# A perceiver block on one core: context, weights and biases given by channel, keys ahead of values, and half of the first four expert pairs run ahead with transposed router logits

### What is the reference?

```python
# x (32, 32, 256), ctx_1024 (32, 257, 256)
# 1: cross attention, 16 heads of 16
q = heads(layernorm(x) @ wq.T + bq)
k = heads(ctx_1024 @ wk.T + bk)
v = heads(ctx_1024 @ wv.T + bv)
x = x + merge(softmax(q @ k.T / 4) @ v) @ wo.T + bo
# 2: self attention, 16 heads of 64
q, k, v = split(layernorm(x) @ qkv_w + qkv_b)
q, k = rope(q, k)
x = x + merge(softmax(q @ k.T / 8) @ v) @ out_w + out_b
# 3: mixture of experts
y = layernorm(x)
p = softmax(y @ router_w + router_b)                 # 64 experts
tw, ti = top_k(p, 8); tw = tw / tw.sum()
routed = sum(cw[e] * (silu(y @ w1[e] + b1[e]) @ w2[e] + b2[e]) for e in range(64))   # hidden 64
shared = sum(silu(y @ sw1[i] + sb1[i]) @ sw2[i] + sb2[i] for i in range(2))          # hidden 512
x = x + routed + shared
```

### What was edited?

- The host hands over the context transposed per batch (`keys_t`, channels on partitions), its last rows (`last_t`), the four weights transposed and the biases as columns. TensorE's transposes of all of these are gone; ScalarE and VectorE split from SBUF and no longer from PSUM, into two context buffers each.
- In a step of stage 1 keys come ahead of values. ScalarE does `ctx_hi(b + 2)` at the start of its step, ahead of the exponentials; VectorE does `ctx_lo(b + 2)` after the normalising, ahead of its half of `probs_t`. The last key is copied by ScalarE.
- Layernorm's root is exp(-0.5 ln(v)) on ScalarE, in the same table set as the softmax's Exp.
- GpSimd makes the bias rotation over steps 20 to 31 (before: 24 to 31), and its wide value bias has its own buffers and does not wait for the last keys.
- In the first token half hidden layers 0 to 3 and the outputs of 0 and 1 run ahead, between the last parts of stage 2; the SiLU table is loaded in between.
- The router's 48 matmuls of 64 columns become 12 of 512 columns into a transposed result, copied to SBUF and transposed back by 4 transposes.

```diff
-LN_STEPS = 7
+LN_STEPS = 6
+HIDDEN = ((0, 0), (1, 0), (2, 0), (3, 0), (0, 1), (1, 1), (2, 1), (3, 1))
...
-        cT_hi = sb("cT_hi", [P, KD, KC * P], F32R, stack=x1)
-        cT_lo = sb("cT_lo", [P, KD, KC * P], F32R, stack=x1)
+        cT_hi = [sb(f"cT_hi{i}", [P, KD, KC * P], F32R, stack=x1) for i in range(2)]
+        cT_lo = [sb(f"cT_lo{i}", [P, KD, KC * P], F32R, stack=x1) for i in range(2)]
...
+            def load_ctx(b, par):
+                sp.dma_start(c_raw[par][:], a["keys_t"][bass.ds(b, 1)].rearrange("o p k s -> p (o k) s")).then_inc(c_in[par], 16)
+
+            load_x(0)
+            load_w(WK)
+            sp.dma_start(cl[:], a["last_t"]).then_inc(s["cl_in"], 16)
+            load_ctx(0, 0)
             load_w(WQ)
             load_w(WV)
...
-            for j in (6, 7):
+            piece = 0
+            for j in (5, 6, 7):
                 for r in range(4):
                     step(j, r, last=(j * 4 + r == B - 1))
-                    rotate_bias((j - 6) * 4 + r)
-
-            pool.wait_ge(s["k_ps"], B)
-            pool.wait_ge(s["bcol_ready"], 1)
+                    if r != 1 and piece < 2 * QKC * CH // WC // 2:
+                        rotate_bias(piece)
+                        piece += 1
+
+            pool.wait_ge(s["bias_in"], 16)
...
# ScalarE
+                nc.scalar.activation(lnv[:, lo:hi], vare[:, lo:hi], ACT.Ln).then_inc(s["ln_ready"], 1)
+                act.wait_ge(s["ln_ready"], norms[0])
+                nc.scalar.activation(rstd0[:, lo:hi], lnv[:, lo:hi], ACT.Exp, scale=-0.5).then_inc(s["std_ready"], 1)
...
-            def step(b, par, first=False, last=False, ctx=True):
+            def step(b, par, pair, first=False, last=False, ctx=True):
+                if ctx and not last:
+                    ctx_hi(b + 2, par, pair)
                 softmax(b, par, first)
...
+                if not last:
+                    keys(b + 1)
+                    values(b + 1, 1 - par)
...
-                    values(b + 1, 1 - par)
-                    keys(b + 1)
-                    if ctx:
-                        ctx_hi(b + 2)
                 probs_t(b)
...
+            nc.scalar.preload_act_table_set(SILU_SET)
+            early_half(0, 0)
+            early_half(1, 0)
+            nc.scalar.preload_act_table_set(EXP_SET)
+            mixed_hi(TT - 1, (5, 7))
...
# VectorE
                 normalise(b, par, first)
                 if not last:
-                    last_key(b + 1)
+                    if ctx:
+                        ctx_lo(b + 2, par)
                     probs_t(b)
-                    if ctx:
-                        ctx_lo(b + 2)
...
# TensorE
-            def weight_t(w):
-                pe.wait_ge(w_in[w], 16)
-                for k in range(KD):
-                    for o in range(KD):
-                        ins = nc.tensor.transpose(ps[:, W_BANK[w], k * D + o * P:k * D + (o + 1) * P], w_raw[:, w, o, k * P:(k + 1) * P], ident[:])
-                ins.then_inc(s["wT_ps"], 1)
...
-            def ctx_t(par, pair):
-
-                pe.wait_ge(c_in[par], 16 * (pair + 1))
-                for k in range(KD):
-                    for c in range(KC):
-                        ins = nc.tensor.transpose(ps[:, WORK, (k * KC + c) * P:(k * KC + c + 1) * P],
-                                                  c_raw[par][:, c, k * P:(k + 1) * P], ident[:])
-                ins.then_inc(s["cT_ps"], 1)
...
-                    values(b + 1)
-                    keys(b + 1)
-                    if ctx:
-                        pe.wait_ge(s["v_ready"], b + 2)
-                        ctx_t(par, pair)
+                    keys(b + 1, 1 - par)
+                    values(b + 1, 1 - par)
...
-            def logits(t):
...
+            def logits():
+                for c in range(KD):
+                    for n, (w, x) in enumerate(((rw_hi, xT_hi), (rw_hi, xT_lo), (rw_lo, xT_hi))):
+                        for i in range(2):
+                            ins = nc.tensor.matmul(ps[0:E, LTB[i]], w[:, c], x[:, c, i * HT:(i + 1) * HT],
+                                                   start=c == 0 and n == 0, stop=c == KD - 1 and n == 2)
+                ins.then_inc(s["lgT_ps"], 1)
+
+            def logits_t():
+                pe.wait_ge(s["lgT_ready"], 1)
+                for t in range(TT // 2):
+                    ins = nc.tensor.transpose(ps[:, LGB, t * P:(t + 1) * P], lgT[:, t * P:(t + 1) * P], ident[:])
+                ins.then_inc(s["lg_ps"], 1)
...
             hidden_half(1, 1, 0)
             head_out(TT - 2, 1)
-            pe.wait_ge(s["rw_ready"], 1)
-            for t in range(TT // 2 - 1):
-                logits(t)
-            head_mix(TT - 1, 1, False, 4)
+            pe.wait_ge(s["silu_done"], 1)
+            pe.wait_ge(s["w1_ready"], 3)
+            hidden_half(0, 2, 0)
+            head_mix(TT - 1, 1, False, (5, 7))
...
+            pe.wait_ge(s["w2_ready"], 1)
+            out_half(0, 0, 0, first=True).then_inc(s["y_half"], 1)
+            pe.wait_ge(s["x2_ready"], TT - 1)
+            head_out(TT - 1, 1)
             stream_t(2)
             stream_t(3)
...
+            out_half(1, 1, 0).then_inc(s["y_half"], 1)
             stream_t(4)
             stream_t(5)
...
+            hidden_half(1, 3, 0)
             pe.wait_ge(s["x3T_ready"], len(X3))
             pe.wait_ge(s["x2_ready"], TT)
             hidden_half(0, 0, 1)
             hidden_half(1, 1, 1)
-            logits(TT - 1).then_inc(s["lg_ps"], 1)
+            pe.wait_ge(s["rw_ready"], 1)
+            logits()
```

More of the change, by code:

```diff
@@ L108, in perceiver @@
         vl = sb("vl", [P, KD, B], stack=x1)
-        c_raw = [sb(f"c_raw{i}", [P, KC, D], stack=x1) for i in range(2)]
-        cT_hi = sb("cT_hi", [P, KD, KC * P], F32R, stack=x1)
-        cT_lo = sb("cT_lo", [P, KD, KC * P], F32R, stack=x1)
+        cl = sb("cl", [P, KD, B], stack=x1)
+        c_raw = [sb(f"c_raw{i}", [P, KD, KC * P], stack=x1) for i in range(2)]
+        cT_hi = [sb(f"cT_hi{i}", [P, KD, KC * P], F32R, stack=x1) for i in range(2)]
+        cT_lo = [sb(f"cT_lo{i}", [P, KD, KC * P], F32R, stack=x1) for i in range(2)]
         kT = sb("kT", [P, KD, SK + 1], stack=x1)
@@ L128, in perceiver @@
         wraw = [sb(f"wraw{i}", [P, WC], stack=x1) for i in range(4)]
+        bva_hi, bva_lo = ([sb(f"bva_{n}{i}", [P, 4, P], F32R, stack=x1)[:] for i in range(2)] for n in ("hi", "lo"))
         x1.close()
@@ L184, in perceiver @@
         cwb = [sb(f"cwb{i}", [P, T], stack=x3) for i in range(RING)]
+        h_hi = [wqkv_hi[:, 0, (i + 1) * T:(i + 2) * T] for i in range(2)]
+        h_lo = [wqkv_lo[:, 0, (i + 1) * T:(i + 2) * T] for i in range(2)]
+        yT = sb("yT", [P, KD, T], stack=x3)
+        lgT = yT[:, 0, 0:HT]
+        sb("behind_x2", [P, 4552], stack=x3)
         hid = [sb(f"hid{i}", [P, T], stack=x3) for i in range(2)]
-        h_hi = [sb(f"h_hi{i}", [P, T], F32R, stack=x3) for i in range(2)]
-        h_lo = [sb(f"h_lo{i}", [P, T], F32R, stack=x3) for i in range(2)]
-        yT = sb("yT", [P, KD, T], stack=x3)
         x3.close()
@@ L607, in softmax, with last_rows @@
                                          accum_out=sums[par][:, g:g + 1]).then_inc(s["probs_ready"], 1)
+            def last_rows(dst, bias, n):
+                act.wait_ge(s["kl_ps"], n + 1)
+                for m in range(KD):
+                    ins = nc.scalar.activation(dst[:, m], ps[:, 3 + 3 * n, m * B:(m + 1) * B], ACT.Identity, bias=bias[:, m:m + 1])
+                ins.then_inc(s["kl_ready"], 1)
+                act.wait_ge(s["kl_ready"], n + 1)
             def probs_t(b):
@@ L635, in _ @@
+            ctx_hi(0, 0, 0)
             weight_hi(WQ)
+            weight_hi(WV)
+            act.wait_ge(s["bias_in"], 16)
+            act.wait_ge(s["k_zero"], 1)
+            last_rows(kl, bk, 0)
             stream_half(0)
             stream_half(1)
[L638 to L643, removed]
@@ L644, in _ @@
-            act.wait_ge(s["bcol_ready"], 1)
+            keys(0)
+            ctx_hi(1, 1, 0)
+            norm_std(TT // 2, TT)
             queries(0)
             queries(1)
-            norm_std(TT // 2, TT)
-            act.wait_ge(s["ncl_ready"], 1)
-            ctx_hi(0)
-            load_table(ACT.Exp)
-            act.wait_ge(s["kl_ps"], 1)
-            act.wait_ge(s["k_zero"], 1)
-            for dst, bias, n in ((kl, bk, 0), (vl, bv, KD)):
-                for m in range(KD):
-                    ins = nc.scalar.activation(dst[:, m], ps[:, 3, (n + m) * B:(n + m + 1) * B], ACT.Identity, bias=bias[:, m:m + 1])
@@ L656, in _ @@
-            ins.then_inc(s["kl_ready"], 1)
-            act.wait_ge(s["kl_ready"], 1)
-            keys(0)
             values(0, 0)
-            stream_half(2)
-            stream_half(3)
             weight_hi(WO)
-            ctx_hi(1)
-            step(0, 0, first=True)
-            with act.Fori(0, B // 2 - 2) as i:
-                step(i * 2 + 1, 1)
-                step(i * 2 + 2, 0)
-            step(B - 3, 1)
```

(151 more changed lines are left out.)

304 lines of the change are left out of this document (134 added, 170 removed).

### What does the profiler show before the change?

One profiled execution on the slowest core, in us unless ns is written; L12 is line 12 of the kernel. 1 busy time (PEld: TensorE's weight loads), 2 busy tenths in 40 slices (PEclk: granted clock), 3 DMA queues, 4 the chain that ended last, 5 costly groups with the idle time before them and its releaser, 6 DMA issues.

```text
span 651.7 us, 13316 instructions
## 1 busy us (share of the span) xinstructions
PE 619.0 (95%) x4260; PEld 525.3 (81%) x4260; DVE 494.7 (76%) x899; ACT 336.6 (52%) x780; POOL 404.5 (62%) x425
## 2 busy tenths in 40 slices
PE   4999999999999978799999988999999999999997
PEld 4888888888888867688888876888888888888884
DVE  6588888888888876977887778556677777777773
ACT  3666676666666640433344456464444444444441
POOL 2376756565769894455555783047777777777950
PEclk9899999999999998989999998899999999999999
DMA  6212112212112001100000001002975555656501
GB/s 216 106 50 72 49 53 67 72 50 72 49 48 72 16 0 46 36 1 2 1 0 1 17 1 49 0 18 66 213 175 139 143 138 142 145 145 145 129 2 64
DMA packets 37821, 45.78 MB, mean 70 GB/s; under 512 B 6218, under 2 KB 29348, under 8 KB 37668
## 3 DMA queue, kind: packets, MB, share of 16 engines
q1 hardware_dynamic: 37796, 45.46, 26.2%
HBM read 44.14 MB, written 1.31 MB: 70 GB/s over the span
## 4 chain that ended last, share of the span: by engine, by line
PE 78%; DVE 10%; ACT 4%; POOL 4%; issue 2%; DMA 1%; DVEq 0%; SPq 0%; ACTq 0%; POOLq 0%
PE ps L1229 20%; PE ps L1230 19%; PE ps L1231 19%; PE ps L1297 5%; PE ps L1309 4%; PE ps L1324 4%; ACT sc L691 2%; PE ps L1266 2%; PE ps L1445 2%; PE ps L1455 2%; DVE rsin L984 1%; DVE rcos L979 1%; POOL probs L411 1%; DVE oT_lo L1020 1%; DMA w_raw<-in_L_xattn_wq 1%
## 5 line engine op out<-in xcount | busy, mean ns | idle before, releaser
L502 POOL TENSOR_TENSOR w_hi<-w_raw,ones 128x256 fp32r<-128x256 f32 x80 | 76.2, 952 | 72.5 <-PE ps L1231 72.5
L1159 DVE TENSOR_TENSOR h_lo<-hid,h_hi 128x512 fp32r<-128x512 f32 x80 | 72.4, 945 | 62.5 <-ACT h_hi L783 62.5
L411 POOL TENSOR_TENSOR probs<-probs,rsum 128x512 f32<-128x512 f32 x32 | 48.4, 1511 | 64.7 <-DVE rsum L886 64.7
L783 ACT ACTIVATE h_hi<-hid 128x512 fp32r<-128x512 f32 x80 | 46.3, 624 | 81.0 <-PE ps L1231 78.6
L504 POOL TENSOR_TENSOR w_lo<-w_raw,w_hi 128x256 fp32r<-128x256 f32 x80 | 83.6, 1046 | 6.3
L606 ACT ACTIVATE probs<-ps,nmax 128x257 f32<-128x257 f32 x128 | 59.0, 474 | 36.8 <-DVE nmax L873 36.8
L1175 DVE TENSOR_TENSOR hid<-hid,cwb 128x512 f32<-128x512 f32 x64 | 71.9, 1160 | 0.8 <-ACT hid L773 0.6
L773 ACT ACTIVATE hid<-ps,hbias 128x512 f32<-128x512 f32 x80 | 54.9, 688 | 33.6 <-PE ps L1231 30.7
L490 POOL TENSOR_TENSOR rot<-rcos,rbias 128x512 f32<-128x512 f32 x28 | 36.0, 1285 | 56.1 <-DVE rcos L979 56.1
L1229 PE MATMUL ps<-xT_hi,w_hi 128*128 128x512 f32 x160 | 63.9, 399 | 3.9 <-ACT sc L691 3.1
L1230 PE MATMUL ps<-xT_lo,w_hi 128*128 128x512 f32 x160 | 63.9, 399 | 0.0
(11 more groups left out here) (215 smaller groups left out, 1766.9 us busy)
## 6 DMA issues: line engine op xcount, KB each, us to landing
cwb<-cw_scratch SPq DMA_DIRECT2D x64, 256.0 KB, 4.0
c_raw<-in_ctx SPq DMA_DIRECT2D x32, 256.0 KB, 2.7
w_raw<-in_L_ffn_w SPq DMA_DIRECT2D x64, 128.0 KB, 3.5
wraw<-in_L_attn_qkv_w SPq DMA_DIRECT2D x24, 128.0 KB, 2.1
w_raw<-in_L_ffn_sw SPq DMA_DIRECT2D x16, 128.0 KB, 2.5
resid<-in_x SPq DMA_DIRECT2D x2, 512.0 KB, 4.0
w_raw<-in_L_attn_qkv_b SPq DMA_DIRECT2D x1, 1024.0 KB, 5.0
wraw<-in_L_attn_out_w SPq DMA_DIRECT2D x8, 128.0 KB, 2.0
```

Of the source, the lines that this page charges most:

```text
L411: nc.gpsimd.tensor_tensor(pair, pair, rsum[:, 0:2].unsqueeze(2).to_broadcast([P, 2, KC * P]), ALU.mult)\
L502: nc.gpsimd.tensor_tensor(hi, raw, one, ALU.mult).then_inc(s["ffn_hi_ready"], 1)
L783: nc.scalar.activation(h_hi[par][:, i * HT:(i + 1) * HT], hid[par][:, i * HT:(i + 1) * HT], ACT.Copy)\
L1159: nc.vector.tensor_tensor(h_lo[par][:, cols], hid[par][:, cols], f32(h_hi[par][:, cols]), ALU.subtract)\
```

### How long did it take before?

| | before |
|---|---|
| median of three runs | 649.34 us |
| profiled execution, its own time | 653.46 us |
| its span | 651.7 us |
| TensorE busy | 619.0 us (95%) |
| VectorE busy | 494.7 us (76%) |
| ScalarE busy | 336.6 us (52%) |
| GpSimd busy | 404.5 us (62%) |
| share of TensorE in the chain that ended last | 78% |
| bytes moved | 45.78 MB, mean 70 GB/s |
| mean granted TensorE clock | 0.983 of full speed |

### What did the forecast say?

The prediction took TensorE to bound all three stages. Gains of 12 + 3 + 2 + 2 + 3 = 22 us off 649.3 us gave 627.3 us, range 617 to 637.

### What happened to the run time?

Change in run time: -3.1%.

The changed kernel took 630.94 us (median of four runs, 629.65 to 631.77) against 649.98 us for the kernel before beside it (four runs, 648.5 to 651.04): ratio 0.9694, 95% interval 0.9671 to 0.9716, so 19.0 us faster. The forecast was 627.3 us, range 617 to 637.

A forecast was written before the change was run, and what follows sets the result against it.

The forecast's parts named there:

- Stage 1: 32 steps of stage 1: four context transposes of 0.44 us gone, 14.1 us, counted as 12 us for the softmax chain.
- Start: Start of the kernel: sixteen weight transposes go, 1.8 us, and keys no longer wait for all of them; 3 us gained.
- Between stages 1 and 2: Between these stages: TensorE's 2.1 us wait for the wide value bias goes; 2 us gained.
- Between stages 2 and 3: Between these stages: shorter router, 2 us, plus hidden halves filling a wait and less time at half clock, 3 us.
- router 2: Between stages 2 and 3: 48 narrow matmuls, 5.3 us, become 12 wide ones and 4 transposes, 3.1 us; 2 us gained.
- filling and clock 3: Between stages 2 and 3: hidden halves partly fill the 3.1 us ScalarE wait, less idling shortens half clock; 3 us gained.
- The steady expert loop is unchanged: Expert loop: no change in its time expected, so it adds nothing to the forecast sum.
- The strongest way to the other side: Stage 1: ScalarE's early high split makes TensorE wait 0.6 us a step, 5 us loss, 653 us total; slower given 0.02.

### Why the prediction held, and which steps of it were off

**The main cause.** The kernel got 19.0 us faster, and the largest part of that is that stage 1's steps got shorter: 30 steps fell from 197.89 to 187.34 us, 10.6 us of the 21.7 us between the two traces. It takes both halves of the change, TensorE's transposes of the context gone and the softmax chain shortened by a new order on the other engines. With four transposes put back on TensorE in every step and all else changed, those 30 steps took 194.20 us and the kernel 638.1 us; with the transposes gone but VectorE's low split of the context back ahead of the softmax's maxima, 195.94 us and 641.7 us; with neither part undone, 187.34 us and 630.9 us. TensorE's own work and the softmax chain were about equally long before, so the change less one of the two gives 2 to 4 us and the whole change 10.6 us. (1.2 us of each of these three gains is put down to the bias rotation on GpSimd, see below, which none of the runs undid. The run with the low split back kept ScalarE's high split ahead of the exponentials; what the missing transposes give in the old order as a whole, no run shows.)

**Stage 1, forecast 12 us, measured 10.6 us (9.4 without a gain from GpSimd that was not forecast): mechanism right, size too high.** The prediction took off 0.44 us of transposes in 32 steps, 14.1 us, and kept 2 us back for a softmax chain with 0.2 us of slack. The step shortened by 0.35 us on average, 0.31 us in the first 25. The softmax chain took back more than was kept for it, in two places. TensorE's transposes of the probabilities take 1.09 us, where with the four context transposes put back they took 0.97: TensorE reaches them sooner and waits half way for GpSimd's normalising, 0.12 us a step. And what was not seen is that VectorE's low split, whose inputs both come from SBUF now, takes 2.13 us instead of 0.88 us beside GpSimd's normalising, so VectorE's copy of the transposed probabilities comes late and the mix starts 1.16 us after the scores instead of 1.07. That the distance is due to the split was shown by moving the split behind the copy: it fell to 1.07 us. But there the split delays the maxima, which costs more. Its place ahead of the copy is the better one. Also not seen: 1.2 us of the 10.6 us come from GpSimd, by the traces alone. In the last five steps before, which took 6.79 us each where the first 25 took 6.56, it was full of the bias rotation, and TensorE waited twice for its normalising, 1.4 us in all; the change spreads the rotation over four more steps, and the last steps after are no longer than the others.

**Start, forecast 3 us, measured 3.2 us.** In line with the forecast: 16 weight transposes are gone, and the first matmul starts at 7.25 us in place of 8.35. The figure is a rough one, though: in five of the other kernels, whose start is all but the same, that stretch took 29.9 to 31.3 us, and 30.9 in the changed kernel.

**Between stages 1 and 2, forecast 2 us, measured 3.7 us: the term was too small.** The wait of 2.1 us for the value bias went, as said. But TensorE had run at 0.62 and 0.53 of full clock for 4 us right behind that wait, 1.7 us lost, and that went with it: none of the seven traces without the wait has a slow clock there. No run put the wait back alone.

**Between stages 2 and 3, forecast 5 us (router 2, filling and clock 3), measured 7.0 us.** The router's 2 us were right: 48 narrow matmuls take 5.28 us and the new form 3.2. The clock was put too low: this stretch lost 4.9 us to it in the trace before and nothing in the trace after, while TensorE's idling hardly fell (4.75 to 4.12 us). Part of that is luck of the one execution: in a kernel with the same work in the same order and 8 unused bytes in memory the clock of this stretch fell to 0.76 and 0.90 over 10 us, 1.7 us lost. With the expert work held back until the last transposes the kernel took 638.1 us, 6.1 us more: TensorE idled 4.3 us more, and the clock dropped to 0.62 and 0.70, up to 3.4 us lost. So running ahead pays by both, the idle time it fills and the clock behind it. The narrow router put back cost 4.7 us, and its stretch took 5.1 us more, of which the matmuls themselves are 2.1. The rest is clock, 1.5 us ahead of them, as in the kernel with the 8 bytes, and 1.5 us right behind them, where the kernel before had half clock too and the six kernels with the wide router had none.

**"The steady expert loop is unchanged": wrong, it lost 2.9 us.** This is the step that failed, and it hid most of the 3.7 us that the two gaps gave above forecast. 1.3 us of it is pace: the hidden layers' matmuls start every 0.233 us instead of 0.228 us. With 8 unused bytes per partition put back where a dropped buffer of 8 bytes had been, the pace was 0.228 us again, the 1.3 us came back, and the kernel took 629.0 us; with 64 bytes it stayed at 0.233 us and 631.1 us. (The two whole times lie within each other's noise; the paces do not.) The other 1.6 us are one stretch at the half clock in the last output (its 12 matmuls took 4.46 us in place of 2.90), which of the six further kernels run three show and three do not; no run says what decides it.

Terms of 3, 12, 2, 5 and 0 became 3.2, 10.6, 3.7, 7.0 and -2.9 (and 0.2 in stage 2). Their sum, 21.7 us, fits the forecast of 22 because the misses cancel, which is luck; and the medians moved by 19.0 us, since the profiled execution of the kernel before was one of its longer ones. The strongest way to the other side, that the high split moved ahead of the exponentials would make TensorE wait in each step, did not come: the maxima start 0.93 us after the scores on average, where they had started after 1.30 us, and that outweighed it. (Its sum is 1 us short besides: a loss of 5 us with all other gains eaten is 654.3 us, not 653.)

### What carries over to other kernels?

Where the busiest engine and a chain across the others are about equally long, a change that shortens mainly one of them gives little (2 to 4 us here) and one that shortens both a lot (10.6 us): read from one step's timeline how long before its use each input is ready, and move what stands ahead of the chain's first link. When an input moves from PSUM to SBUF, look at what GpSimd does at that moment: the same VectorE pair took 0.88 us alone and 2.13 us beside it. And count a gap of the busiest engine together with the clock around it: the two stretches between the stages lost 6.6 us to the slow clock in the trace before, more than the 2.7 us of idling that the change removed there. A single trace shows one outcome of it, so compare the clock of several runs before a gain is put down to it.

### What did the runs show of the hardware that was not expected?

- The pace of fp32r matmuls of 512 columns depends on where operands stand in SBUF: 0.2283 or 0.2327 us each, switched by 8 bytes and not by 64. The loop's other 12 matmuls moved the other way and less, 0.2333 before and with 8 bytes, 0.2323 in the changed kernel.
- A VectorE instruction on 2 elements a partition took 1.00 us beside GpSimd's normalising in the kernel before (the copy of the last key, 28 of 31 times in one group, mean 991 ns) and 163 ns the one time it ran ahead of the loop, where no normalising runs. Nothing of TensorE waited for it, so its going gave nothing by itself.
- An idle time of 2.6 us (at 396 us in the changed kernel) was followed by full clock there, and by 0.76 and 0.90 in the kernel that differs from it by 8 unused bytes alone; of the six kernels with that gap two show the drop and four do not. The length of the gap and the work around it do not decide by themselves.
- Half clock also came without a gap just before it: in the last output of the expert loop of the changed kernel, where TensorE had been busy throughout the 7 us ahead (612 to 619 us, clock 1.00). Three of the six further kernels show the same and three do not.
